# Spills of y issued by ScalarE, and the last copy in halves

**Profile.** One profiled execution on the slowest core, in us unless ns is written; L12 is line 12 of the kernel. 1 busy time (PEld: TensorE's weight loads), 2 busy tenths in 40 slices (PEclk: granted clock), 3 DMA queues, 4 the chain that ended last, 5 costly groups with the idle time before them and its releaser, 6 DMA issues.

```text
span 346.4 us, 5380 instructions
## 1 busy us (share of the span) xinstructions
PE 338.0 (98%) x2027; PEld 208.7 (60%) x2027; DVE 268.1 (77%) x288; ACT 136.0 (39%) x128; POOL 40.5 (12%) x144
## 2 busy tenths in 40 slices
PE   7999999999998899999999999999999999999996
PEld 6999999999965544444444444444444444444443
DVE  0567999867777867887878787878777788787876
ACT  1555555555573452343434233241323424222220
POOL 3222222265642000000000000000000000000000
DMA  7999999999999336999999999999999999999964
GB/s 251 416 408 415 413 413 415 411 414 421 415 417 412 118 129 181 387 338 287 340 292 370 388 416 407 421 316 405 413 365 417 360 414 398 372 286 182 407 271 182
DMA packets 41882, 121.98 MB, mean 352 GB/s; under 512 B 12161, under 2 KB 12418, under 8 KB 41858
## 3 DMA queue, kind: packets, MB, share of 16 engines
q1 hardware_dynamic: 33408, 119.55, 90.6%
q10 hardware_dynamic: 8450, 2.10, 4.8%
HBM read 78.64 MB, written 40.89 MB: 345 GB/s over the span
## 4 chain that ended last, share of the span: by engine, by line
PE 89%; DMA 5%; DVE 3%; ACT 1%; SPq 0%; issue 0%; DVEq 0%
PE ps L468 63%; PE ps L444 25%; DMA y_dram<-slots 3%; DVE y_max L585 3%; DMA slots<-in_x 2%; ACT slots L526 1%; PE ps L504 1%; PE ps L421 0%; SPq L268 0%; DVE slots L640 0%; PE ps L415 0%; SPq L279 0%; ACT x_q L538 0%; SPq L272 0%; DVE all_max L573 0%
## 5 line engine op out<-in xcount | busy, mean ns | idle before, releaser
L468 PE MATMUL ps<-w_qt,x_q 128*128 128x512 f16 x872 | 189.8, 379 | 0.3 <-DVE x_q L648 0.3
L468 PEld LDWEIGHTS ps<-w_qt,x_q 128*128 128x128 f16 x872 | 85.2, 98 | 103.4 <-PE ps L421 0.7
L640 DVE SCALAR_TENSOR_TENSOR slots<-ps,scal,slots 128x1024 f32<-128x1024 f32 (+1 forms) x66 | 82.6, 1251 | 41.8 <-PE ps L468 41.0
L531 ACT ACTIVATE x_q<-slots,scal 128x1024 int16<-128x1024 f32 x52 | 59.7, 1149 | 139.3 <-PE ps L468 139.3
L444 PE MATMUL ps<-w_sel,slots 128*128 128x128 f32 x896 | 101.9, 276 | 2.2 <-DMA slots<-in_x 1.2
L444 PEld LDWEIGHTS ps<-w_sel,slots 128*128 128x128 f32 x896 | 100.7, 192 | 4.7 <-issue 3.0
L585 DVE TENSOR_REDUCE y_max<-slots 128x1 f32<-128x1024 f32 x60 | 72.5, 1219 | 27.7 <-ACT slots L526 27.4
L526 ACT ACTIVATE slots<-ps 128x1024 f32<-128x1024 f32 x61 | 62.1, 1024 | 54.4 <-PE ps L444 44.5
L633 DVE TENSOR_TENSOR slots<-slots 128x1024 f32<-128x1024 f32 x64 | 77.8, 1218 | 1.6 <-DMA slots<-in_x 1.6
L360 POOL COPY w_sel<-slots 64x64 f32 x112 | 26.4, 236 | 61.5 <-PE ps L444 51.4
L468 PE MATMUL ps<-w_qt,slots 128*128 128x512 f16 x128 | 28.9, 379 | 0.0
(11 more groups left out here) (33 smaller groups left out, 32.7 us busy)
## 6 DMA issues: line engine op xcount, KB each, us to landing
slots<-in_x SPq DMA_DIRECT2D x116, 512.0 KB, 10.2
out<-slots SPq DMA_DIRECT2D x63, 512.0 KB, 9.1
y_dram<-slots SPq DMA_DIRECT2D x14, 512.0 KB, 11.5
slots<-y_dram SPq DMA_DIRECT2D x14, 512.0 KB, 12.4
slots<-in_ffn_wt SPq DMA_DIRECT2D x8, 512.0 KB, 9.9
slots<-in_x_half SPq DMA_DIRECT2D x8, 512.0 KB, 11.0
slots<-in_x SPq DMA_DIRECT2D x4, 256.0 KB, 7.0
slots<-in_cond_w SPq DMA_DIRECT2D x1, 512.0 KB, 4.0
```

Of the source, the lines that this page charges most:

```text
L468: return pe.matmul(product_at(buf)[:, half_out], weights[:, c * P:(c + 1) * P].bitcast(F16), w_qt[:, c, half_out], start=(c == 0), stop=(c ...
L531: act.activation(x_q_of(n), y, ACT.Copy, scale=scal[:, 1:2]).then_inc(s_round, 1)
L640: dve.scalar_tensor_tensor(xn, product, scal[:, 2:3], xn, ALU.mult, ALU.add).then_inc(s_fin, 1)
```

**Old kernel.**

| What | Value |
|---|---|
| median of 3 runs | 347.95 us (347.69 to 348.03) |
| profiled execution, and its span | 348.22 us, 346.4 us |
| TensorE busy over the span | 338.0 us (98%) |
| VectorE, ScalarE busy | 268.1 us (77%), 136.0 us (39%) |
| slices of the page that end at 112.6 us, and at 121.2 us | 412 GB/s, 118 GB/s |
| chain of waits: TensorE's second-stage products | 219.45 us, from 122.33 us |
| chain of waits: last spill, from issue to landing | 11.60 us, from 95.26 us |
| spills issued by SyncE | 14 of 512 KB, median 11.5 us to landing |

**Reference program.**

```python
y = einsum('bct,bcd->bdt', x, weights[condition])        # x: 128 x 64 x 1024, f32; 16 tables of 64 x 64
s_x = max(max|y| / 448, 1e-12);  y_q = round(clip(y / s_x, -448, 448))
s_w = max(max|w| / 448, 1e-12);  w_q = round(clip(w / s_w, -448, 448))   # w: 1024 x 1024
out = x + einsum('bsi,oi->bso', y_q, w_q) * (s_x * s_w) + bias
```

**Change tried.** ScalarE issues each spill itself, right behind the copy that it sends out, after a wait on that copy; SyncE's queue then has only loads in the first stage. The spills' semaphores are eight instead of five. The copy of pair 62 is made in two halves, the one with the columns that the unread products overwrite first; three unread products instead of five start after that half, and the spread of the maximum waits for the second.

```diff
-TRANSIT = 5
+TRANSIT = 8
...
+        s_copyfirst = sem("last_copy_first_half_done")
...
-            def spill(p):
-                sp.wait_ge(s_ycopy, 2 + copies(p))
-                j = spilled.index(p)
-                sp.dma_start(y_dram[j * P:(j + 1) * P, :], slots[:, y_slot(p), :]).then_inc(s_spill[j % TRANSIT], 16)
-
...
-                if p - 1 in spilled:
-                    spill(p - 1)
...
             pe.wait_ge(s_wclip, TC)
             y_of(PAIRS - 1)
+            pe.wait_ge(s_yred, 2 + PAIRS - 1)
+            pe.wait_ge(s_copyfirst, 1)
+            keep_busy(3)
             pe.wait_ge(s_ycopy, 2 + len(copied))
-            pe.wait_ge(s_yred, 2 + PAIRS - 1)
-            keep_busy(5)
             spread_max(1)
             keep_busy(6).then_inc(s_warm, 1)
...
-                act.activation(slots[:, slot, :], y_at(p), ACT.Copy).then_inc(s_ycopy, 1)
+                if p == copied[-1]:
+                    act.activation(slots[:, slot, BANK:], y_at(p)[:, BANK:], ACT.Copy).then_inc(s_copyfirst, 1)
+                    act.activation(slots[:, slot, 0:BANK], y_at(p)[:, 0:BANK], ACT.Copy).then_inc(s_ycopy, 1)
+                else:
+                    act.activation(slots[:, slot, :], y_at(p), ACT.Copy).then_inc(s_ycopy, 1)
+                if p in spilled:
+                    j = spilled.index(p)
+                    act.wait_ge(s_ycopy, 2 + copies(p))
+                    act.dma_start(y_dram[j * P:(j + 1) * P, :], slots[:, slot, :]).then_inc(s_spill[j % TRANSIT], 16)
```

**Forecast.** At the first stage's end, x transfers and VectorE's chain of maxima were taken to bind; the second stage is TensorE-bound. Gains of 0.1 and 0.55 us make 0.65: 347.95 - 0.65 = 347.3 us, range 346.2 to 348.1.

**Outcome.** About level: a run takes 0.29% more time than it did.

The changed kernel takes 349.03 us (median of 11 runs, 348.62 to 350.41) against 348.02 us for the kernel before beside it: a ratio of 1.0029, 95% interval 1.0019 to 1.0038. It is slower by about 1.0 us, outside the forecast range. The profiled execution took 349.04 us, with a span of 347.3 us.

A forecast was written before the change was run, and what follows sets the result against it.

The forecast's parts named there:

- The step that failed: End of first stage: pair 57 starts at 108.23 us when its x lands; same bytes before it, so no shift.
- The last spill's wait: End of first stage: ScalarE's 2.95 us wait until 106.88 us vanishes, but freeing VectorE earlier wins only about 0.1 us.
- The tail: After 118 us: halved copy and three unread products gain about 0.55 of 0.85 us; a weight load of 0.2-0.3 us shows.
- the spread wait for the maximum alone: Tail: three products run from about 118.85 to 119.6 us, so the scale's spread waits only for the maximum.
- The way to slower: First stage's end: spills beside loads hold up x, or issuing holds ScalarE's copies; pair 57 1.5 us later, 348.8 us; slower 0.09.
- The other half of that way: First stage's end: ScalarE's issuing of spills holds up its copies, the alternative route to pair 57 starting 1.5 us later.

**Why the prediction was wrong.**

**The main cause.** The change makes the kernel slower because two spills, sent early through a queue of their own, pass the load of pair 31 while it waits in SyncE's queue. That load takes 14.58 us instead of 12.2 us, but TensorE wants it 12.5 us after its issue (seven pairs of 1.787 us), and so TensorE stands still for 2.10 us at 63 us; later it makes up only part of this. With the spills put back into SyncE's queue, and all else as changed, the kernel took 347.72 us instead of 349.03 us. With only the two spills of pairs 25 and 26 in ScalarE's queue it took 350.94 us, of which 1.6 us go with a fall of TensorE's clock after a longer wait. With all fourteen in ScalarE's queue but issued four copies later it took 348.03 us.

**The step that failed.** The prediction held that TensorE starts pair 57, near 108 us, when its x lands, and that this could not shift, since the bytes moved before that landing are the same in both kernels. The bytes were the same, and the DMA engines moved 413 to 415 GB/s from 40 to 60 us in both kernels. Yet the products of pair 57 end at 111.63 us instead of 110.25 us, and not because of their x, for which they no longer wait. The argument needs a consumer that waits for bytes all along. TensorE did not: before, its products run from 8.59 to 66.05 us without a gap that shows in the chain, at 1.787 us a pair, and in that stretch the tightest load lands 0.3 us before it is wanted. Two limits met there, TensorE's pace and the transfers, and the sum counted only the second: it had no term for a wait of TensorE in the middle of the stage, which measured 2.10 us. In the traces the changed kernel was 2.8 us behind the one with the spills put back at the end of pair 32 (68.94 against 66.17 us) and 1.7 us behind when the second stage began (123.14 against 121.44 us). Of the 1.1 us between, 0.7 us is shorter waiting: from 100 to 110 us TensorE's waits come to 0.43 us in the changed kernel and to 1.15 us in the other, 0.62 us of it for x of pair 57. Between the medians of the two kernels the difference is 1.3 us.

**What the loads' latencies would have shown.** The prediction's rows begin at 106 us, the end of the stage. In the kernel before, the load of pair 31 took 12.2 us of the 12.5 us that it had; that row was there to be read, and two spills of 0.524 MB, at 413 GB/s 2.5 us, could not pass it without making TensorE wait. Loads issued at 84 to 88 us took as long there, 12.3 and 12.5 us.

**The last spill's wait.** The prediction put the 2.95 us for which ScalarE waited for the last spill at 0.1 us, and that was right: in the changed kernel the wait is gone, and VectorE starts on pair 58 0.02 us after its copy instead of 0.10 us. With the spills put back into SyncE's queue ScalarE still waits 2.70 us there, in the fastest kernel of those run (347.72 us).

**The tail.** Forecast to gain 0.55 us by the halved copy and the two products less, it gains 0.52 us between the traces (4.15 to 3.63 us). With the tail changed and the spills put back the device time is 0.9991 of the kernel before, with an interval of 0.9981 to 1.0, a smaller gain, but consistent with it. The size was right; of the order, one thing was not. The prediction had the spread wait for the maximum alone, but the three products ended 0.13 us after the maximum was ready (121.10 against 120.97 us).

**The way to slower** named in the prediction was this mechanism, at the wrong place: spills served beside the loads would hold up pair 57 by 1.5 us, 348.8 us in all. Slower had 9 chances in 100. That 348.8 us lies close to the measured 349.03 us is in part luck, as the load that was held up is another. The other half of that way, ScalarE held up by issuing, is not seen: between copies it idles 0.76 us with or without a spill.

**Arbitration.** In a stretch of 0.3 us from 59.0 us the changed kernel's DMA view counts for the two queues

```profile
q10 hardware_dynamic: 17, 0.07, 56.9%
q1 hardware_dynamic: 17, 0.06, 50.1%
```

17 packets each (the columns are packets, MB and the time of the packets as a share of the 16 engines): while both queues have transfers under way the new one takes half of the engines' time, however much waits in the old one. Over the 5 us from 58.5 to 63.5 us it is 277 against 287 packets. It does not start at once: from 57.4 to 57.7 us, 2.4 us after the first of the two spills was issued, all packets are still those of SyncE's queue. The Trainium skill, "DMA: Bandwidth & Descriptors", section "Queues, rings and completion order", says that each DMA engine takes its queues by turns, a packet at a time; the near-equal counts agree with that, though they do not show the turns one by one. The Trainium skill says on the same page, in "Issuing engines are not separate DMA queues", that transfers started by several engines interleave on the same 16 DMA engines and that only issue time is saved; the unchanged 413 to 415 GB/s agree, but the 1.3 us between the kernels with and without the second queue show that the order can cost as well.

**What to carry to other kernels.**

When a transfer that nobody waits for moves to a second queue, it does not only leave the first one: it can pass what stands in it. List each load's time from issue to landing against the time until it is wanted, over the whole stage and not at its end alone; if the transfer time of the moved bytes (here 2.5 us) is above the least slack (here 0.3 us, at the load of pair 31), the engine that wants the load can be made to wait. "The same bytes in all" settles the time of an engine that always waits for data; one that runs at its own pace makes up what it lost only where it would have waited anyway.

**What the hardware showed beyond that.**

- A wait of 3.31 us of TensorE was followed by a granted clock of 0.50 (1.2 GHz), and two pairs took 5.43 us; after a wait of 2.10 us the clock stayed at 1.00 and they took 3.81 us. So the longer wait cost 1.62 us on top of itself. One of the changed kernel's eleven runs, 350.41 us, has a mean clock of 0.995, against 0.999 to 1.000 in the other ten and 0.990 to 0.995 in the six runs of the kernel with the 3.31 us wait; it was not traced, so its cause is open.
- Two spills in a second queue delayed a load by 3.3 us when the other spills stayed in the first queue, though their bytes are worth 2.5 us; with all spills in the second queue the delay was 2.8 us by landing times (64.99 against 62.22 us). The rest was not explained.
